# A token tower on one core: the projection stage by pairs, convolution in the products, and C products behind the feed

## The chip, the core and the metric

The kernel runs on one core of a Trainium2 chip. The metric is the device time of the whole program in microseconds (us), lower is better. The engines are PE (TensorE, matmuls), DVE (VectorE), ACT (ScalarE), POOL (GpSimd) and SP (SyncE, which issues most DMAs).

## The reference, cut to what matters

A tower of two layers over 32 sequences of 512 tokens, 64 columns each: an embedding, a state-space block with a Fourier mixer, an expert layer, graph attention and a second expert layer. The diff touches the state-space block:

```
h = layernorms(x);  xm, res = split(h @ w_in)                    # 128 columns each
xc = silu(causal_conv4(xm) + conv_b)                            # u in the kernel
dt, B, C = split(xc @ w_xproj)                                   # 4, 48, 48 columns
delta = softplus(dt @ w_dt + b_dt)
decay = exp(delta*A);  guard from the reversed cumsum of delta   # per state n of 48
y = sum_n C_n * guard_n * scan(decay_n, delta*u*B_n) + u*D
x = x + (y * silu(res)) @ w_out;  then the Fourier mixer
```

## The kernel before, in words

Stages run one after another: `embed`, `mamba_inputs` (from line 451; the projection stage), `selective_scan` (from line 697), `expert_ffn`, `edge_attention`, `gelu_experts`. Between stages everything is drained. Inside a stage each engine has its own written program, and counters (semaphores) order them. `Slots` makes a software pipeline: slot k of each engine's program works on item k, k + 1, k - 1 or k - 2, and a `Fori` loop repeats the unrolled slots.

**Projection stage**, one slot per sequence, 32 of them. POOL copies a sequence's tokens into `cur` (L520). PE turns them with four transposes (L539), DVE copies them to `mT` (L592), PE makes `xm` and `res` (L554, L555). DVE does the causal convolution as one product and three multiply-adds (L572, L576). ACT makes the gate and u with Silu (L639, L644). PE makes dt (4 rows) and B and C (96 rows) from u (L547, L548), DVE copies dt (L599), PE spreads it with `w_dt` (L561). ACT and DVE make softplus as max(x, 0) + ln(1 + exp(-|x|)) (L631, L633, L635 on ACT, L588 and L605 on DVE). B and C are split into three bf16 parts: ACT copies the rows (L649) and the high part (L651), DVE subtracts (L609), ACT makes the middle part (L653), DVE the low part (L611). DVE makes the suffix sum `after` by a scan (L615), POOL the product `du` (L525). SP stores gate, u, delta, after, du, c and bc to DRAM (L664), seven DMAs a sequence. Exp, Ln and Silu lie in three function tables, and ACT loads one ahead of each change (ACT_TABLE_LOAD).

**Scan stage**, one slot per pair of sequences (16), each with 48 states n in an inner, unrolled loop. For each n: PE spreads B_n over 128 partitions (L890 into `ps_b`, two buffers), DVE multiplies by du (`feed`, L1248), DVE scans (L1254, into one of 4 buffers `h`), ACT makes decay (L1141) and guard (L1147; 6 buffers each, three states of one kind and then three of the other because the tables differ), POOL multiplies h by guard into `hg` (L1173; one buffer for each place in a trio of states). Then comes the product with C_n into `ch` (6 buffers): two states of each trio on POOL, with C rows that SP loads broadcast from DRAM (L1180, L848), the third on DVE in two halves, with C_n spread by PE into the one bank `ps_c` (L1264, L890). PE adds `ch` into `ps_y` through the identity (L920). The work of the previous pairs is hung on fixed places n of the current one (`mixer`): DVE takes y at n = 7 (`take_y`, L1218), and the output products and the Fourier mixer follow on PE and ACT up to n = 57. PE's first y products of a pair come in slot 7 and wait for `take_y`. The order of each engine's queue is fixed by hand:

```
vec, slot n:  weight(half of an earlier third state), feed(n), mixer steps, scan(n)
pe, slot n:   b_item(n+1), y_item(n-6), c_item(a half), mixer steps
pool, trio:   multiply(n), weight(n-2), multiply(n+1), weight(n), multiply(n+2)
```

## Time and profile before

| what | us |
|---|---|
| median of 3 runs | 6427.01 (6412.55 to 6427.42) |
| the profiled execution's own time | 6411.4 |
| its span | 6409.6 |
| PE busy | 4782.6 (75%) |
| DVE busy | 4940.1 (77%) |
| ACT busy | 4065.9 (63%) |
| POOL busy | 3406.9 (53%) |
| mean granted clock of PE | 0.901 |

The shares are means over stages with different limits. The projection stage lies between 596 and 916 us of the span, the scan stage between 946 and about 4180 us. A granted clock of 1.0 is PE's upper level, 2.4 GHz, and 0.5 its lower, 1.2 GHz. In a row of windows the engines stand in the order PE, PE's weight loads, DVE, ACT, POOL, each with busy us and the count of instructions, then the granted clock, the mean busy share of the 16 DMA engines and GB/s. A timeline row has its start, its duration, the engine, the line and the operation with output and inputs; an f32 matmul is recorded as two instructions (x2).

### The profile page before, as it was taken

The page shows a single profiled execution, that of the slowest core. Times are in us where ns is not written, and L with a number is a line of the kernel's source. Part 1 is how long each engine was busy: PE and PEld are TensorE (multiplying, and loading weights), DVE is VectorE, ACT ScalarE, POOL GpSimd, SP SyncE. Part 2 cuts the span into 40 slices and gives each one's busy share as a digit, 9 for nine tenths or more (in the row PEclk, how much of TensorE's full clock was granted, in tenths as well). Part 3 has the DMA queues.
Part 4 walks back from the last instruction along what each step waited for, and adds up shares of the span by engine and source line. Part 5 has one row for each costly group of instructions (what it writes and reads, how often), then busy time and mean ns, then how long its engine had stood idle before and what let it go on. Part 6 is the DMA issues. An engine that isn't in the chain of part 4 may idle for free. (4 is left out here: it accounts for less than half of the span.)

```text
span 6409.6 us, 71860 instructions
## 1 busy us (share of the span) xinstructions
PE 4782.6 (75%) x17025; PEld 2063.9 (32%) x17025; DVE 4940.1 (77%) x5030; ACT 4065.9 (63%) x4637; POOL 3406.9 (53%) x1763
## 2 busy tenths in 40 slices
PE   8902856678777787777877777757965999999568
PEld 5500212233333333333333333342321333333423
DVE  6788869999999999999999999533235777786543
ACT  2212878888888888888888888533541556566334
POOL 4413129999999999999999999600001000000000
PEclk9999659999999999999999999958985999999589
DMA  3301553333233323233332332100002222221000
GB/s 64 55 28 57 181 171 107 108 110 101 97 108 109 110 100 108 98 109 107 103 108 97 109 107 97 51 28 3 0 1 81 68 68 68 67 68 40 0 13 16
DMA packets 214277, 499.87 MB, mean 78 GB/s; under 512 B 51891, under 2 KB 97032, under 8 KB 208336
## 3 DMA queue, kind: packets, MB, share of 16 engines
q1 hardware_dynamic: 203168, 482.03, 23.5%
q0 software_dynamic: 6272, 9.98, 1.3%
q10 hardware_dynamic: 4508, 4.31, 0.2%
q8 instruction: 104, 1.70, 0.1%
q14 instruction: 225, 1.84, 0.1%
HBM read 394.75 MB, written 101.47 MB: 77 GB/s over the span
## 5 line engine op out<-in xcount | busy, mean ns | idle before, releaser
L1173 POOL TENSOR_TENSOR scan_hg<-scan_h,scan_guard 128x1024 f32<-128x1024 f32 x768 | 1803.7, 2355 | 153.3 <-DVE scan_ch L1264 75.6
L1254 DVE TENSOR_TENSOR_SCAN scan_h<-scan_decay,scan_ps_b 128x1024 f32<-128x1024 f32 x768 | 1756.0, 2286 | 92.9 <-DVE scan_ps_b L1248 0.5
L920 PE MATMUL scan_ps_y<-scan_ch,ident 128*128 128x512 f32 x3072 | 1533.1, 624 | 24.5 <-issue 13.9
L1180 POOL TENSOR_TENSOR scan_ch<-scan_hg,scan_c_rows 128x1024 f32<-128x1024 f32 x512 | 1207.2, 2358 | 0.0
L890 PE MATMUL scan_ps_b<-scan_bc,scan_sel 96*128 96x512 bf16 x1536 | 471.9, 389 | 773.2 <-DVE scan_h L1254 719.9
L1141 ACT ACTIVATE scan_decay<-scan_delta,scan_A 128x1022 f32<-128x1022 f32 x768 | 840.7, 1140 | 249.2 <-DVE scan_h L1254 233.3
L1147 ACT ACTIVATE scan_guard<-scan_after,scan_bias,scan_A 128x1024 f32<-128x1024 f32 x768 | 903.4, 1232 | 68.0 <-POOL scan_hg L1173 64.2
L1248 DVE TENSOR_TENSOR scan_ps_b<-scan_du,scan_ps_b 128x1024 f32<-128x1024 f32 x768 | 934.5, 1217 | 1.3 <-PE scan_ps_b L890 1.3
L2176 DVE TENSOR_REDUCE attn_peaks<-attn_ps_row 128x1 f32<-128x512 f32 x1024 | 656.8, 686 | 234.4 <-PE attn_ps_row L2021 218.1
L920 PEld LDWEIGHTS scan_ps_y<-scan_ch,ident 128*128 128x128 f32 x3072 | 604.5, 198 | 569.4 <-issue 468.5
L2146 ACT ACTIVATE attn_probs<-attn_ps_col 128x1024 f32<-128x1024 f32 x512 | 522.1, 1022 | 408.3 <-PE attn_ps_col L2031 408.2
L1381 POOL COPY moe_route_cur<-moe_T 128x256 f32 x32 | 12.8, 400 | 1204.0 <-SPq L1363 1136.4
L890 PEld LDWEIGHTS scan_ps_b<-scan_bc,scan_sel 96*128 96x128 bf16 x1536 | 107.2, 97 | 1226.8 <-issue 1221.9
L1264 DVE TENSOR_TENSOR scan_ch<-scan_hg,scan_ps_c 128x512 f32<-128x512 f32 x512 | 340.0, 664 | 87.6 <-PE scan_ps_c L890 76.4
L2021 PE MATMUL attn_ps_row<-attn_ks,attn_qs 75*128 75x512 bf16 x1024 | 369.2, 419 | 38.6 <-DMA attn_ks<-scratch_k 15.1
L2031 PE MATMUL attn_ps_col<-attn_qs,attn_ks 78*128 78x512 bf16 x1024 | 325.4, 401 | 34.6 <-DMA attn_qs<-scratch_peak 34.5
L1141 ACT ACT_TABLE_LOAD x255 | 327.2, 1283 | 16.5 <-issue 12.2
L1147 ACT ACT_TABLE_LOAD x256 | 328.4, 1283 | 4.5
L2043 PE MATMUL attn_ps_o<-attn_probs,attn_values 128*32 128x512 f32 x2048 | 295.5, 652 | 1.5 <-ACT attn_probs L2146 1.5
L1770 DVE TENSOR_TENSOR ffn_h<-ffn_h,ffn_ps_g 128x512 f32<-128x512 f32 x64 | 44.0, 688 | 283.4 <-ACT ffn_h L1745 283.4
L539 PE MATMUL pre_ps_m<-ident,pre_cur 128*64 128x128 f32 x128 | 29.6, 377 | 300.3 <-POOL pre_cur L520 300.0
L1622 POOL COPY ffn_x<-ffn_xT 128x512 f32 (+1 forms) x32 | 19.6, 613 | 361.7 <-PE ffn_ps L1640 313.9
(373 smaller groups left out, 6967.3 us busy)
## 6 DMA issues: line engine op xcount, KB each, us to landing
scan_c_rows<-scratch_c SPq DMA_DIRECT2D x512, 512.0 KB, 3.7
scratch_q<-attn_parts SPq DMA_DIRECT2D x96, 192.0 KB, 3.0
attn_qs<-scratch_q SPq DMA_DIRECT2D x32, 576.0 KB
attn_ks<-scratch_k SPq DMA_DIRECT2D x96, 192.0 KB
scratch_bc<-pre_parts SPq DMA_DIRECT2D x32, 288.0 KB, 3.4
target<-in_L_attn_edge_index SPq DMA_DIRECT2D x32, 256.0 KB, 3.5
scratch_gate<-pre_gate SPq DMA_DIRECT2D x32, 256.0 KB, 2.1
scratch_u<-pre_u SPq DMA_DIRECT2D x32, 256.0 KB, 2.3
```

The source lines that it names most:

```text
L890: return nc.tensor.matmul(dst, sel[:, n % PART, :], bc[p][:, n // PART, q, :], start=True, stop=True)
L920: last = nc.tensor.matmul(ps_y[:, q, :], w["ident"][:], ch[n % LAG][:, q, :], start=n == 0, stop=n == DST - 1)
L1141: nc.scalar.activation(decay[n % RING][:, :, 1:], delta[k % 2][:, :, 1:], ACT.Exp, scale=A[:, n:n + 1]).then_inc(decayed, 1)
L1147: nc.scalar.activation(guard[n % RING][:], after[k % 2][:], ACT.Sigmoid, scale=A[:, n:n + 1], bias=bias[:]).then_inc(guarded, 1)
L1173: nc.gpsimd.tensor_tensor(hg[n % TRIO][:], h[n % H_RING][:], guard[n % RING][:], ALU.mult).then_inc(multiplied, 1)
L1180: nc.gpsimd.tensor_tensor(ch[n % LAG][:], hg[n % TRIO][:], c_rows[c_slot(n)][:], ALU.mult).then_inc(pool_weighted, 1)
L1248: vec.tensor_tensor(ps_b[n % 2][:], du[k % 2][:], ps_b[n % 2][:], ALU.mult).then_inc(fed, 1)
L1254: vec.tensor_tensor_scan(h[n % H_RING][:].rearrange("p s t -> p (s t)"), decay[n % RING][:].rearrange("p s t -> p (s t)"), ps_b[n % 2][:]. ...
L1264: vec.tensor_tensor(ch[n % LAG][:, q, :], hg[n % TRIO][:, q, :], ps_c[:], ALU.mult).then_inc((half_weighted, vec_weighted)[q], 1)
L2021: nc.tensor.matmul(ps_row[n % 2][:], qs[m][0:PEAK, h, c * P:(c + 1) * P], ks[m][0:PEAK, h, :], start=True, stop=True).then_inc(row_scored, 1)
L2146: nc.scalar.activation(probs[quad][:, h, c:c + 2, :], ps_col[n % 2][:], ACT.Exp).then_inc(powered, 1)
L2176: vec.tensor_reduce(peaks[k % UNROLL][:, n:n + 1], ps_row[n % 2][:], AX.X, ALU.max).then_inc(row_maxed, 1)
```

## The change

The projection stage works on pairs of sequences (16 slots). PE turns both sequences of a pair at once into `ps_m`, and DVE copies each twice into `m`, the second copy one column later, so that the 128 partitions hold the tokens at two lags. The convolution is folded into two weight tiles, `late` and `later` (w_in times the taps), and PE makes the convolved value with two products into `ps_xm`; `res` stays one product. `w_dtin` and `w_dt` are multiplied once into `w_delta`, so that delta's input is one product of u. DVE copies the B and C rows; POOL does both subtractions of the split; `du` moves from POOL to DVE. Silu, Exp and Ln are each called for both sequences of a pair in a row. Each of the seven stores covers two sequences. In the scan stage the third place of a trio gets a second `hg` buffer (`hg_of`), POOL's multiply waits for the C product of two trios back in place of one, and DVE issues `feed(n)` ahead of the C product in place of behind it.

```diff
+            (w_in[0:D, :], w["L0_attn_w_in"]), (w_in[D:P, :], w["L0_attn_w_in"]),
...
+            (w_dtin[:], w["dt_in_rows"]), (w_dt[:], w["L0_attn_w_dt"]),
+            (taps[:].rearrange("p k d -> p (k d)"), w["conv_rows"].to_broadcast([P, CONV * DIN])),
...
+        pair_shape = [DIN, 2, L]
+        late, later = s.one("late", [P, DIN]), s.one("later", [P, DIN])
...
+        cur = s.two("cur", [P, C, 2, D])
+        m = s.two("m", [P, L + 2])
+        u, gate, delta = s.two("u", pair_shape), s.two("gate", pair_shape), s.two("delta", pair_shape)
...
+        parts, rows = s.two("parts", [2 * DST, 3, 2, L], BF16), s.two("rows", [2 * DST, 2, L])
...
+        ps_m, ps_bc = s.bank("ps_m", [P, L]), s.bank("ps_bc", [2 * DST, L])
+        ps_xm, ps_res, ps_d = s.banks("ps_xm", [DIN, L]), s.banks("ps_res", [DIN, L]), s.banks("ps_d", [DIN, L])
...
+            def copy(i, k):
+                wait(pool, turned, before(i, k - 1))
+                nc.gpsimd.tensor_copy(cur[k % 2][:].rearrange("p c q d -> p q c d"),
+                                      rows3(T, before(i, k) * (2 * C), 2 * C).rearrange("p (q c) d -> p q c d", q=2)
+                                      ).then_inc(cur_ready, 1)
+            def slot(i, k):
+                if k == -1:
+                    copy(i, 0)
+                if live(i, k + 2):
+                    copy(i, k + 2)
+                if live(i, k - 1):
+                    for q in range(2):
+                        wait(pool, mid, seq(i, k - 1, q + 1))
+                        nc.gpsimd.tensor_tensor(parts[(k - 1) % 2][:, 2, q, :], rest[q][:], parts[(k - 1) % 2][:, 1, q, :],
+                                                ALU.subtract).then_inc(split, 1)
+                if live(i, k):
...
+                    for q in range(2):
+                        wait(pool, high, seq(i, k, q + 1))
...
+                        nc.gpsimd.tensor_tensor(rest[q][:], rows[p][:, q, :], parts[p][:, 0, q, :],
+                                                ALU.subtract).then_inc(rest_ready, 1)
...
+            def turn(i, k):
+                wait(pe, cur_ready, through(i, k))
+                wait(pe, m_ready, seq(i, k, 0))
...
+                for c in range(C):
+                    last = nc.tensor.transpose(ps_m[:, c * P:(c + 1) * P],
+                                               cur[k % 2][:, c, :, :].rearrange("p q d -> p (q d)"), w["ident"][:])
+                last.then_inc(turned, 1)
+            def project(i, k, q):
+                wait(pe, m_ready, seq(i, k, q + 1))
...
+                nc.tensor.matmul(ps_xm[q][:], late[:], m[q][:, 2:], start=True, stop=False)
+                nc.tensor.matmul(ps_xm[q][:], later[:], m[q][:, 0:L], start=False, stop=True).then_inc(convolved, 1)
+                nc.tensor.matmul(ps_res[q][:], w_in[0:D, DIN:], m[q][0:D, 2:], start=True, stop=True).then_inc(projected, 1)
+            def spread_bc(i, k, q):
+                wait(pe, u_ready, seq(i, k, q + 1))
+                wait(pe, rows_ready, seq(i, k, q))
...
+                nc.tensor.matmul(ps_bc[:], w_bc[:], u[k % 2][:, q, :], start=True, stop=True).then_inc(bc_done, 1)
+            def spread_dt(i, k, q):
+                wait(pe, u_ready, seq(i, k, q + 1))
...
+                nc.tensor.matmul(ps_d[q][:], w_delta[:], u[k % 2][:, q, :], start=True, stop=True).then_inc(dt_spread, 1)
...
-                    nc.gpsimd.tensor_tensor(du[k % 2][:], delta[k % 2][:], u[(k - 2) % UNROLL][:],
-                                            ALU.mult).then_inc(du_ready, 1)
...
+                    turn(i, k + 1)
+                if live(i, k):
+                    spread_bc(i, k, 0)
+                    spread_dt(i, k, 0)
                 if live(i, k + 1):
+                    project(i, k + 1, 0)
+                if live(i, k):
+                    spread_bc(i, k, 1)
+                    spread_dt(i, k, 1)
                 if live(i, k + 1):
+                    project(i, k + 1, 1)
...
-                vec.tensor_scalar(conv[:], xm[:], taps[:, CONV - 1:CONV], None, ALU.mult).then_inc(tap_done, step.up())
-                for tap in range(CONV - 2, -1, -1):
-                    lag = CONV - 1 - tap
-                    wait(vec, tap_done, step.value)
-                    done = vec.scalar_tensor_tensor(conv[:, lag:], xm[:, 0:L - lag], taps[:, tap:tap + 1],
-                                                    conv[:, lag:], ALU.mult, ALU.add)
...
+                if live(i, k - 1):
+                    for q in range(2):
+                        wait(vec, dt_spread, seq(i, k - 1, q + 1))
...
+                        vec.wait_ge(abs_ready, past(seq(i, k - 1, q + 1)))
+                        vec.tensor_scalar(size[q][:], ps_d[q][:], dt_b[:], 0.0, ALU.add, ALU.max).then_inc(size_ready, 1)
                 if live(i, k + 1):
+                    for q in range(2):
+                        wait(vec, turned, through(i, k + 1))
+                        wait(vec, projected, seq(i, k, q + 1) if live(i, k) else 0)
...
+                        nc.vector.tensor_copy(m[q][0:D, 2:], ps_m[q * D:(q + 1) * D, :])
+                        nc.vector.tensor_copy(m[q][D:P, 3:], ps_m[q * D:(q + 1) * D, 0:L - 1]).then_inc(m_ready, 1)
                 if live(i, k):
...
+                    for q in range(2):
+                        wait(vec, bc_done, seq(i, k, q + 1))
...
+                        nc.vector.tensor_copy(rows[p][:, q, :], ps_bc[:]).then_inc(rows_ready, 1)
                 if live(i, k - 1):
                     p = (k - 1) % 2
+                    for q in range(2):
+                        wait(vec, softened, seq(i, k - 1, q + 1))
+                        wait(vec, size_ready, seq(i, k - 1, q + 1))
...
+                        vec.tensor_tensor(delta[p][:, q, :], size[q][:], soft[q][:], ALU.add).then_inc(delta_ready, 1)
+                    for q in range(2):
+                        wait(vec, delta_ready, seq(i, k - 1, q + 1))
...
+                        vec.tensor_tensor(du[p][:, q, :], delta[p][:, q, :], u[p][:, q, :], ALU.mult).then_inc(du_ready, 1)
+                    for q in range(2):
...
+                        vec.tensor_tensor_scan(after[p][:, q, L - 2::-1], ones[:, 0:L - 1], delta[p][:, q, L - 1:0:-1],
+                                               0.0, ALU.mult, ALU.add).then_inc(after_ready, 1)
...
+            for half, (a, b) in enumerate(((CONV - 1, CONV - 3), (CONV - 2, CONV - 4))):
+                at = slice(half * D, (half + 1) * D)
+                vec.tensor_tensor(late[at, :], w_in[at, 0:DIN], taps[at, a, :], ALU.mult)
+                vec.tensor_tensor(later[at, :], w_in[at, 0:DIN], taps[at, b, :], ALU.mult).then_inc(consts, 1)
...
+                if live(i, k - 1):
+                    for q in range(2):
+                        wait(act, dt_spread, seq(i, k - 1, q + 1))
...
+                        nc.scalar.activation(soft[q][:], ps_d[q][:], ACT.Abs, bias=dt_b[:]).then_inc(abs_ready, 1)
                 if live(i, k):
...
+                    for q in range(2):
+                        wait(act, convolved, seq(i, k, q + 1))
...
+                        nc.scalar.activation(u[p][:, q, :], ps_xm[q][:], ACT.Silu, bias=conv_b[:]).then_inc(u_ready, 1)
+                        wait(act, projected, seq(i, k, q + 1))
...
+                        nc.scalar.activation(gate[p][:, q, :], ps_res[q][:], ACT.Silu).then_inc(gated, 1)
                 if live(i, k - 1):
+                    for q in range(2):
+                        wait(act, abs_ready, seq(i, k - 1, q + 1))
+                        nc.scalar.activation(soft[q][:], soft[q][:], ACT.Exp, scale=-1.0).then_inc(exp_ready, 1)
+                    for q in range(2):
+                        wait(act, exp_ready, seq(i, k - 1, q + 1))
+                        nc.scalar.activation(soft[q][:], soft[q][:], ACT.Ln, bias=1.0).then_inc(softened, 1)
+                if live(i, k):
...
+                    for q in range(2):
+                        wait(act, rows_ready, seq(i, k, q + 1))
...
+                        nc.scalar.activation(parts[p][:, 0, q, :], rows[p][:, q, :], ACT.Copy).then_inc(high, 1)
+                    for q in range(2):
+                        wait(act, rest_ready, seq(i, k, q + 1))
+                        nc.scalar.activation(parts[p][:, 1, q, :], rest[q][:], ACT.Copy).then_inc(mid, 1)
...
                 if live(i, k):
+                    save("u", i, k, u_ready, u[p][:], "u")
+                    save("gate", i, k, gated, gate[p][:], "gate")
+                    save("c", i, k, rows_ready, rows[p][DST:, :, :], "rows")
                 if live(i, k - 1):
+                    save("bc", i, k - 1, split, parts[o][:], "bc")
+                    save("delta", i, k - 1, delta_ready, delta[o][:], "delta")
+                    save("after", i, k - 1, after_ready, after[o][:], "after")
+                    save("du", i, k - 1, du_ready, du[o][:], "du")
...
-        hg = [s.one(f"hg{k}", pair_shape) for k in range(TRIO)]
+        hg = [s.one(f"hg{k}", pair_shape) for k in range(TRIO + 1)]
...
+        def hg_of(n):
+            return hg[n % TRIO + (n // TRIO % 2 if on_vec(n) else 0)]
...
                 if on_vec(n):
-                    pool.wait_ge(vec_weighted, done(vec_item(i, k, n) - 1))
+                    pool.wait_ge(vec_weighted, done(vec_item(i, k, n) - 2))
                 else:
                     pool.wait_ge(pool_weighted, done(pool_item(i, k, n) - 2))
                 pool.wait_ge(scanned, done(item(i, k, n)))
-                nc.gpsimd.tensor_tensor(hg[n % TRIO][:], h[n % H_RING][:], guard[n % RING][:],
+                nc.gpsimd.tensor_tensor(hg_of(n)[:], h[n % H_RING][:], guard[n % RING][:],
                                         ALU.mult).then_inc(multiplied, 1)
...
                     for n in range(DST):
+                        feed(i, k, n)
                         if n % TRIO == 2 and n > 2:
                             weight(i, k, n - TRIO, 0)
                         elif n % TRIO == 0 and n > 3:
                             weight(i, k - 1, DST - 1 - TRIO, 1)
                         elif n in (2, 3) and live(i, k - 1):
                             weight(i, k - 1, DST - 1, n - 2)
-                        feed(i, k, n)
```

## Rows read from the trace of the kernel before

**Rows 1.** Windows: projection stage, then scan; busy us by engine, clock, DMA share, GB/s

```profile
596.00:916.00 320.00, 268.04 (x448) 69.60 (x448) 252.02 (x355) 270.97 (x351) 52.39 (x64) 0.68 0.52 183
...
1500.00:3500.00 2000.00, 1546.12 (x4591) 676.45 (x4590) 1886.63 (x1355) 1664.54 (x1717) 1907.08 (x820) 0.96 0.31 105
```

**Rows 2.** ACT lines 649 and 639: ns min/median/max, first and last start

```profile
L649 ACT ACTIVATE pre_bc_rows<-pre_ps_bc x32: 573/580/582, 613.4 to 904.9; 96x512 f32<-96x512 f32 x32
...
L639 ACT ACT_TABLE_LOAD  x31: 1283/1283/1283, 596.1 to 895.7; - x31
```

**Rows 3.** Windows: one stretch of 20 us in the projection stage

```profile
721.00:741.00 20.00, 20.00 (x28) 5.36 (x28) 16.94 (x25) 17.23 (x23) 3.20 (x4) 0.50 0.52 176
```

**Rows 4.** DVE timeline, scan stage: start, us, line, operation

```profile
2045.34 0.66 DVE L1264 TENSOR_TENSOR scan_ch<-scan_hg,scan_ps_c 128x512 f32<-128x512 f32 x1
2045.92 1.22 DVE L1248 TENSOR_TENSOR scan_ps_b<-scan_du,scan_ps_b 128x1024 f32<-128x1024 f32 x1
2047.27 2.29 DVE L1254 TENSOR_TENSOR_SCAN scan_h<-scan_decay,scan_ps_b 128x1024 f32<-128x1024 f32 x1
2049.47 0.66 DVE L1264 TENSOR_TENSOR scan_ch<-scan_hg,scan_ps_c 128x512 f32<-128x512 f32 x1
...
2057.16 0.66 DVE L1264 TENSOR_TENSOR scan_ch<-scan_hg,scan_ps_c 128x512 f32<-128x512 f32 x1
```

**Rows 5.** POOL timeline, scan stage, one trio apart

```profile
2045.03 2.36 POOL L1180 TENSOR_TENSOR scan_ch<-scan_hg,scan_c_rows 128x1024 f32<-128x1024 f32 x1
...
2056.74 2.37 POOL L1180 TENSOR_TENSOR scan_ch<-scan_hg,scan_c_rows 128x1024 f32<-128x1024 f32 x1
```

**Rows 6.** Line 1218 (take_y) over the whole span

```profile
L1218 DVE SCALAR_TENSOR_TENSOR scan_y<-scan_y,scan_skip,scan_ps_y x16: 1272/1272/1281, 1167.2 to 4123.5; 128x1024 f32<-128x1024 f32 x16
```

**Rows 7.** Groups, 1500 to 3500 us: count, busy, mean ns, idle before, releasers

```profile
L1173 POOL TENSOR_TENSOR scan_hg<-scan_h,scan_guard 128x1024 f32<-128x1024 f32 x486 | 1141.6, 2356 | 92.9 <-DVE scan_ch L1264 45.3 <-DVE scan_h L1254 24.8 <-PE scan_ps_y L920 7.6
...
L1264 DVE TENSOR_TENSOR scan_ch<-scan_hg,scan_ps_c 128x512 f32<-128x512 f32 x324 | 215.2, 664 | 55.1 <-PE scan_ps_c L890 44.0 <-issue 11.1
```

**Rows 8.** DVE timeline, slots 7 and 8 of a pair

```profile
2151.46 1.21 DVE L1248 TENSOR_TENSOR scan_ps_b<-scan_du,scan_ps_b 128x1024 f32<-128x1024 f32 x1
2152.58 0.41 DVE L1233 TENSOR_TENSOR scan_out<-scan_ps_f,scan_r 128x256 f32<-128x256 f32 x1
...
2159.97 0.69 DVE L1264 TENSOR_TENSOR scan_ch<-scan_hg,scan_ps_c 128x512 f32<-128x512 f32 x1 [3.59 <-PE scan_ps_c L890]
```

**Rows 9.** Groups of the projection stage, DVE and PE

```profile
L615 DVE TENSOR_TENSOR_SCAN pre_after<-pre_ones,pre_delta 128x511 f32<-128x511 f32 x32 | 38.7, 1211 | 0.0
...
L539 PE MATMUL pre_ps_m<-ident,pre_cur 128*64 128x128 f32 x128 | 29.6, 377 | 300.3 <-POOL pre_cur L520 300.0
...
L588 DVE TENSOR_SCALAR pre_size<-pre_ps_delta,pre_dt_b 128x512 f32<-128x512 f32 x32 | 23.2, 726 | 0.1
...
L592 DVE COPY pre_mT<-pre_ps_m 64x512 f32<-64x512 f32 x32 | 21.5, 673 | 7.9 <-PE pre_ps_m L539 7.9
...
L605 DVE TENSOR_TENSOR pre_delta<-pre_size,pre_soft 128x512 f32<-128x512 f32 x32 | 21.5, 671 | 2.4 <-ACT pre_soft L635 2.4
```

**Rows 10.** Line 525 (du on POOL) over the stage

```profile
L525 POOL TENSOR_TENSOR pre_du<-pre_delta,pre_u x32: 1260/1262/2232, 622.2 to 912.6; 128x512 f32<-128x512 f32 x32
```

**Rows 11.** PE timeline, two projections, at the lower and the upper level

```profile
606.13 1.91 PE L555 MATMUL pre_ps_res<-pre_mT,pre_w_in 64*128 64x512 f32 x2
...
613.13 1.02 PE L555 MATMUL pre_ps_res<-pre_mT,pre_w_in 64*128 64x512 f32 x2
```

**Rows 12.** Timeline of DVE and POOL near the end of the projection stage

```profile
912.56 1.22 DVE L615 TENSOR_TENSOR_SCAN pre_after<-pre_ones,pre_delta 128x511 f32<-128x511 f32 x1
912.61 2.23 POOL L525 TENSOR_TENSOR pre_du<-pre_delta,pre_u 128x512 f32<-128x512 f32 x1 [5.54 <-DVE pre_delta L605]
```

**Rows 13.** PE timeline, scan stage: y product, C selection

```profile
2046.00 1.88 PE L920 MATMUL scan_ps_y<-scan_ch,ident 128*128 128x512 f32 x4
2047.72 0.38 PE L890 MATMUL scan_ps_c<-scan_bc,scan_sel 96*128 96x512 bf16 x1
```

More of the change, by code:

```diff
@@ L479, in mamba_inputs @@
         s = Stage(nc, ctx, "pre")
-        cur = s.two("cur", [P, C, D])
-        mT = s.one("mT", [D, L])
-        conv = s.one("conv", [DIN, L])
-        UNROLL = 4
-        u = [s.one(f"u{p}", [DIN, L]) for p in range(UNROLL)]
-        gate, delta = s.two("gate", [DIN, L]), s.two("delta", [DIN, L])
-        after, du, ones = s.two("after", [DIN, L]), s.two("du", [DIN, L]), s.one("ones", [DIN, L])
-        parts, bc_rows = s.two("parts", [2 * DST, 3, L], BF16), s.two("bc_rows", [2 * DST, L])
@@ L501, in mamba_inputs @@
+        abs_ready, exp_ready, softened = (s.counter(n) for n in ("abs_ready", "exp_ready", "softened"))
+        delta_ready, after_ready, du_ready = (s.counter(n) for n in ("delta_ready", "after_ready", "du_ready"))
         x_saved = s.counter("x_saved")
-        in_dram = {name: s.counters(f"{name}_saved") for name in ("gate", "bc", "rows", "delta", "after", "du")}
-        u_saved = [s.counter(f"u_saved{p}") for p in range(UNROLL)]
+        saved = {name: s.counters(f"{name}_saved") for name in ("gate", "u", "bc", "rows", "delta", "after", "du")}
@@ L606, in slot @@
-                if live(i, k - 1):
-                    wait(vec, high, through(i, k - 1))
-                    wait(vec, split, before(i, k - 1))
-                    vec.tensor_tensor(rest[:], ps_bc[:], parts[p][:, 0, :], ALU.subtract).then_inc(rest_ready, 1)
-                    wait(vec, mid, through(i, k - 1))
-                    vec.tensor_tensor(parts[p][:, 2, :], rest[:], parts[p][:, 1, :], ALU.subtract).then_inc(split, 1)
-                if live(i, k - 2):
-                    wait(vec, delta_ready, through(i, k - 2))
-                    is_saved(vec, "after", i, k - 2)
-                    vec.tensor_tensor_scan(after[k % 2][:, L - 2::-1], ones[:, 0:L - 1], delta[k % 2][:, L - 1:0:-1],
-                                           0.0, ALU.mult, ALU.add).then_inc(after_ready, 1)
@@ new lines, in _ @@
+            vec.memset(ones[:], 1.0)
+            for p in range(2):
+                last = vec.memset(after[p][:, :, L - 1:L], 0.0)
+            last.then_inc(consts, 1)
+            for half, (a, b) in enumerate(((CONV - 1, CONV - 3), (CONV - 2, CONV - 4))):
+                at = slice(half * D, (half + 1) * D)
+                vec.tensor_tensor(late[at, :], w_in[at, 0:DIN], taps[at, a, :], ALU.mult)
+                vec.tensor_tensor(later[at, :], w_in[at, 0:DIN], taps[at, b, :], ALU.mult).then_inc(consts, 1)
@@ L636, in slot @@
-                if live(i, k):
-                    wait(act, projected, through(i, k))
-                    is_saved(act, "gate", i, k)
-                    nc.scalar.activation(gate[k % 2][:], ps_res[k % 2][:], ACT.Silu).then_inc(gated, 1)
-                    wait(act, convolved, through(i, k))
-                    wait(act, xdbl, before(i, k - 1))
-                    wait(act, du_ready, before(i, k - 3))
-                    wait(act, u_saved[k % UNROLL], pipe.round_of(i, k) * 16)
-                    nc.scalar.activation(u[k % UNROLL][:], conv[:], ACT.Silu, bias=conv_b[:]).then_inc(u_ready, 1)
@@ L645, in slot @@
-                if live(i, k - 1):
-                    q = (k - 1) % 2
-                    wait(act, xdbl, through(i, k - 1))
-                    is_saved(act, "rows", i, k - 1)
-                    nc.scalar.activation(bc_rows[q][:], ps_bc[:], ACT.Copy).then_inc(rows_ready, 1)
-                    is_saved(act, "bc", i, k - 1)
-                    nc.scalar.activation(parts[q][:, 0, :], ps_bc[:], ACT.Copy).then_inc(high, 1)
-                    wait(act, rest_ready, through(i, k - 1))
-                    nc.scalar.activation(parts[q][:, 1, :], rest[:], ACT.Copy).then_inc(mid, 1)
+                if live(i, k - 1):
+                    for q in range(2):
+                        wait(act, dt_spread, seq(i, k - 1, q + 1))
+                        wait(act, delta_ready, seq(i, k - 2, q + 1) if live(i, k - 2) else 0)
+                        nc.scalar.activation(soft[q][:], ps_d[q][:], ACT.Abs, bias=dt_b[:]).then_inc(abs_ready, 1)
```

192 lines of the change are left out of this document (74 added, 118 removed).

## The prediction

> **What bounds the kernel now.** I read the busy shares by slice first, then the windows of the two stages that the diff touches, then each stage's groups and its timeline. The projection stage lasts 320 us (596 to 916), the scan stage sixteen pairs of 197 us (below). In the projection window no engine is full: PE is busy 268 us, ACT 271, DVE 252, at a granted clock of 0.68 [rows 1]. The beat is one sequence per 9.40 us, (904.9 - 613.4) / 31 [rows 2]. ACT is busy 270.97 / 32 = 8.47 us of it, 3 x 1.283 us of that table loads [rows 1, 2], and most of its remainder is the hand-over of the bf16 split to DVE and back. So the stage runs at ACT's pace, with PE close behind, since PE stands at the lower of its levels (1.2 GHz) for stretches. [rows 3] shows one of 20 us, PE busy for all of it and still at 0.50.
>
> In the scan stage the reader is to see two engines nearly tied. DVE runs a trio of states in 2057.16 - 2045.34 = 11.82 us without a gap [rows 4]. POOL runs its five products in 2056.74 - 2045.03 = 11.71 us [rows 5]. A pair of sequences takes (4123.5 - 1167.2) / 15 = 197.1 us [rows 6]; the last of these 16 rows lies in the tail, so this is good to a few tenths. DVE's account of a pair is 16 x 11.82 = 189.1, plus waits ahead of its C products, 55.1 us in the 2,000 us window or 5.4 a pair [rows 7], plus 2.6 left for the small steps of the mixers. POOL's is 16 x 11.71 + 2.36 for the gate product = 189.7; the rest is waiting, of which 45.3 us in 2,000 (4.5 a pair) is for DVE's C product to free hg [rows 7]. The largest single wait is at slots 7 and 8: take_y follows the sum at 2152.58, PE's two queued y products wait for it, the C selection comes after them, and DVE waits 3.59 us [rows 8]. So DVE sets the pace, and when it stalls, POOL stalls with it through hg.
>
> **The projection part, per pair.** ACT keeps every activation but the two row copies (0.58 each [rows 2]) and does three table loads a pair instead of six: 2 x 8.47 - 3 x 1.283 - 2 x 0.58 = 11.9 us. DVE has 2 sizes, 4 m copies, 2 row copies, 2 delta, 2 du, 2 suffix scans: 2 x 0.726 + 6 x 0.673 + 4 x 0.67 + 2 x 1.211 = 10.6 us [rows 9], with du at delta's price; the convolution, dts copy and two split subtractions are gone. POOL has four subtractions at 1.26 us, the price of its old du product [rows 10], and a copy: below 6 us. PE's count stays: two convolution products, res, bc, delta per sequence, so ten per pair, as before, but one turn instead of two. At the clock mix of before that is 2 x 268.04 / 32 = 16.75 less a turn, 29.6 / 32 = 0.9 [rows 1, 9]: 15.8 us. At the upper level a product takes 1.02 us, at the lower 1.91 [rows 11]: 10 to 11 us or about 20. DMA moves 3.4 MB a pair; it moved 183 GB/s at a share of 0.52 [rows 1] and would need 210 in 16 us, with runs twice as long, so I cost it at nothing.
>
> The cycle is not the longest sum alone. High part (ACT), rest (POOL), mid part (ACT) is a chain at the end of each ACT slot: with 1.26 us for rest against 0.63 for a conversion, ACT stands some 1.4 us. PE must reach the second bc product before that chain, after the first bc, dt and a three-product project; at the upper level it does, at the lower it comes some 4 us too late (six products of 0.9 us more, less 1 to spare). Then there is DVE against POOL: the POOL product that started at 912.61, beside DVE's suffix scan at 912.56, took 2.23 us where the median is 1.26, and it ended one full 1.26 us after the scan's end [rows 10, 12]. Now delta, du and the suffix scans (5.1 us) meet the rest subtractions in the same part of the slot. I charge 1.2 us for one such block in the chain. Sum: 11.9 + 1.4 + 1.2 + 0.5 for PE coming late = 15.0, and PE's own 15.8 at the old clock mix; I take 16.0. Bounds: 14.2 (neither blocks nor low clock) and 20 (low level throughout). Sixteen of them are 256, plus 25 for fill and drain (a pair's first turn and projection at low level, some 9 us; the last pair's softplus, delta, du and suffix scans and its stores, some 14; weights folded ahead, four small products and one matmul, 2, bounded by 0 and 3). That is 281 against 319: **-38 us**, between -67 and +26.
>
> The Trainium skill, SBUF — State Buffer, section "Who interferes with whom", says that a VectorE instruction with two SBUF inputs contends with a GpSimd instruction that reads SBUF, the second to issue being held until the first ends. The trace agrees in the one pair of rows just read; taken at its word for every overlap it is a rival below.
>
> **The scan part.** Before, an item with a C product runs product, feed, scan in 2049.47 - 2045.34 = 4.13 us; of that feed to scan is 1.35, scan to the next 2.20, product to feed 0.58 [rows 4]. Feed to an independent instruction is 2152.58 - 2151.46 = 1.12 [rows 8]. With the product between feed and scan the item is 1.12 + 0.58 + 2.20 = 3.90, because the product fills the time in which the scan waited for the feed's own signal. That saves 0.23 twice a trio: 11.36 us. A pair on DVE is then 16 x 11.36 + 2.6, plus 1.1 for the waits without a releaser (11.1 us in 2,000 [rows 7], once per loop turn), plus what is left at slot 8, 3.59 - 1.12 = 2.5: 188.0. That is below POOL's 189.7, so **POOL becomes the bound**. Its hg wait goes, because a trio's third product now alternates between two buffers and needs the C product of two trios back. DVE can be ahead by about two items (its product n - 3 needs POOL's multiply), some 7 us, enough to cover both 2.5 and 2.3. POOL has its own loop turn, hidden in waits of up to 1.2 us now: 0.6 a pair. Sum 190.3; I take 191.0 for small waits. Bounds 190.3 and 197.1. Nothing is queued behind a new wait: the extra buffer needs no load, and SP's queue is unchanged. Fifteen pairs x 6.1 = 91.5, and the first, which has no mixer beside it, 16 x 0.11 = 1.8: **-93 us**.
>
> **Sum.** -38 - 93 = -131. The profiled execution's 6411.4 us becomes 6280. The median of the runs, 6427.0, stands 15.6 above it; carried over, the forecast is 6296 us.
>
> **Rivals.**
> (a) PE stands at the lower level throughout the projection stage. For it: [rows 3]. Against it: the two convolution products and the folded delta product fill 128 rows and 128 columns, where before one had 4 rows and one 4 columns, and the scan's full products run at 0.96 [rows 1]. 16 x 20 + 25 = 345, +26; 6427 + 26 - 93 = 6360.
> (b) DVE and POOL take turns for all their two-input work: 5.1 + 5.0 us in series, with both rest subtractions held in the chain: cycle 17.8, 310 us in all, -9; 6325.
> (c) ACT's cycle with neither block nor late PE: 14.2, -67; 6267.
> (d) The scan does not get faster: POOL waits as long for something else (guard, c rows, h), so that the edit does not do what it says. Against it: in [rows 7] the C product is the largest releaser. 6427 - 38 = 6389.
> (e) Slower than before. PE works in order, and its selection for the second half waits for the first half's product, which now comes after the feed: 1.12 + 0.66 = 1.78 us after the scan's end. PE gets there at 2047.72, 2.4 us after 2045.34 [rows 4, 13], so 0.6 is spare, and DVE wants the half another 2.3 us later than it is there. If the half product is more than 2.9 us late (held, say, by POOL's multiply), each of 16 halves costs up to a feed, 1.22: 16 x 16 x 1.22 = +312, no gain beside it; 6427 + 312 - 38 = 6701.
> (f) (a) and (d) together: no change.
>
> **How the numbers follow.** Chances: forecast 0.58, (c) 0.12, (b) 0.10, (a) 0.09, (d) 0.07, (e) 0.02, (f) 0.02. A measurement of this kernel can tell about 0.3%, 19 us. Faster by more than that: all but (e) and (f), less 0.01 for the edges, 0.95; within it 0.03; slower 0.02. The range 6240 to 6370 takes in (a), (b), (c) and the bounds; (d), (e), (f) and the forecast's edges, 0.2 together, are left out. Range and chances lean on the scan part, which alone is worth over 1%.
>
> **What would show it.** Projection: pair beat near 16 us, one table load of each kind per pair, PE clock above 0.7, POOL subtractions of over 2 us where they meet DVE's delta, du or suffix scans. Scan: feed, product, scan in 3.90 us; POOL products back to back at 11.71 a trio; pair period near 191; no wait of POOL for the C product; DVE's idle time now ahead of products, waiting for POOL. I am wrong if the pair period stays over 194, if POOL idles over 3 us a pair, or if the projection stage is over 300 us long.

## The result, and the profile after

The changed kernel takes 6262.3 us (median of 5 runs, 6258.5 to 6274.2), the kernel before 6424.8 (5 runs): a ratio of 0.9755, interval 0.9740 to 0.9769. Forecast: 6296, range 6240 to 6370. The profiled execution took 6259.8, span 6258.0, against 6409.6.

Three lines say where the time went: the start of the scan stage (line 1182, decay), take_y (line 1259), and the beat of the projection stage (line 664, Abs, twice a pair). Each gives min/median/max in ns and the first and last start in us. The two windows behind them have the columns of [rows 1].

```profile
L1182 ACT ACTIVATE scan_decay<-scan_delta,scan_A x768: 1127/1132/1152, 921.0 to 3934.9; 128x1022 f32<-128x1022 f32 x192
```

```profile
L1259 DVE SCALAR_TENSOR_TENSOR scan_y<-scan_y,scan_skip,scan_ps_y x16: 1270/1272/1281, 1133.5 to 3979.1; 128x1024 f32<-128x1024 f32 x16
```

```profile
L664 ACT ACTIVATE pre_soft<-pre_ps_d,pre_dt_b x32: 667/671/687, 621.3 to 877.0; 128x512 f32<-128x512 f32 x32
```

```profile
596.00:856.00 260.00, 184.40 (x371) 67.98 (x372) 154.91 (x208) 169.02 (x243) 116.79 (x77) 0.82 0.53 195
1500.00:3500.00 2000.00, 1578.88 (x4741) 701.50 (x4739) 1937.19 (x1410) 1727.53 (x1796) 1981.45 (x853) 0.96 0.33 110
```

| stretch of the span | before | after | difference |
|---|---|---|---|
| start to first decay | 946.5 | 921.0 | -25.5 |
| first decay to first take_y | 220.7 | 212.5 | -8.2 |
| 15 pair periods | 2956.3 (197.1 each) | 2845.6 (189.7) | -110.7 |
| last take_y to the end | 2286.1 | 2278.9 | -7.2 |

The four add to -151.6, the difference of the spans. The last row is no gain: in the other kernels below that stretch came out between 2269 and 2302 us, whatever had been edited.

The projection stage beats at (877.0 - 0.6 - 621.3) / 15 = 17.0 us a pair (0.6 is the second Abs), where 16.0 was forecast. Its PE clock rose from 0.68 to 0.82. PE is now busy 184.40 x 17.0 / 260 = 12.1 us of a beat, DVE 10.1, ACT 11.05, POOL 7.6 (the last with the time in which it was held, below): nobody is full, and the beat is a chain. ACT's groups of 600 to 856 us say which waits are in it (count | busy, mean ns | idle time before, releaser):

```profile
L673 ACT ACTIVATE pre_u<-pre_ps_xm,pre_conv_b 128x512 f32<-128x512 f32 x30 | 20.7, 688 | 10.9 <-PE pre_ps_xm L566 10.7
...
L691 ACT ACTIVATE pre_parts<-pre_rows 96x512 bf16<-96x512 f32 x29 | 17.9, 622 | 26.7 <-DVE pre_rows L622 26.6
L694 ACT ACTIVATE pre_parts<-pre_rest 96x512 bf16<-96x512 f32 x28 | 17.4, 622 | 48.4 <-POOL pre_rest L540 48.4
```

Per pair that is 48.4 / 14 = 3.5 us for POOL's rest, 1.8 for the B and C rows, which PE makes late, and 0.7 for xm; with 11.05 of work, 17.05. The largest of these waits in the timeline, with all engines in one fence:

```profile
700.22 1.28 DVE L632 TENSOR_TENSOR pre_delta<-pre_size,pre_soft 128x512 f32<-128x512 f32 x2
...
701.04 4.85 POOL L540 TENSOR_TENSOR pre_rest<-pre_rows,pre_parts 96x512 f32<-96x512 f32 x1 [0.84 <-ACT pre_parts L691]
...
701.42 1.28 DVE L637 TENSOR_TENSOR pre_du<-pre_delta,pre_u 128x512 f32<-128x512 f32 x2
...
702.62 2.33 DVE L641 TENSOR_TENSOR_SCAN pre_after<-pre_ones,pre_delta 128x511 f32<-128x511 f32 x2
...
705.93 0.63 ACT L694 ACTIVATE pre_parts<-pre_rest 96x512 bf16<-96x512 f32 x1 [4.44 <-POOL pre_rest L540]
```

POOL's subtraction, 1.15 us when free, took 4.85. It started under the second delta and ended at 705.89, 0.94 us after DVE's last suffix scan (704.95). DVE ran delta, du and suffix scans without a gap, and POOL was held for all that was left of that run, 3.7 us, not for one instruction.

Not every pair went so. Two pairs earlier POOL got in at an instruction's end, and DVE was held in its place:

```profile
665.35 1.15 POOL L540 TENSOR_TENSOR pre_rest<-pre_rows,pre_parts 96x512 f32<-96x512 f32 x1 [8.11 <-ACT pre_parts L691]
667.13 1.54 POOL L540 TENSOR_TENSOR pre_rest<-pre_rows,pre_parts 96x512 f32<-96x512 f32 x1 [0.62 <-ACT pre_parts L691]
667.58 2.65 DVE L637 TENSOR_TENSOR pre_du<-pre_delta,pre_u 128x512 f32<-128x512 f32 x2
...
679.83 1.15 POOL L540 TENSOR_TENSOR pre_rest<-pre_rows,pre_parts 96x512 f32<-96x512 f32 x1 [6.56 <-ACT pre_parts L691]
...
699.05 1.16 POOL L540 TENSOR_TENSOR pre_rest<-pre_rows,pre_parts 96x512 f32<-96x512 f32 x1 [8.11 <-ACT pre_parts L691]
...
716.78 1.15 POOL L540 TENSOR_TENSOR pre_rest<-pre_rows,pre_parts 96x512 f32<-96x512 f32 x1 [8.11 <-ACT pre_parts L691]
```

The time from one pair's first rest subtraction to the next pair's is that pair's own beat. Of the second to the fifteenth pair, 14 in all, ten had a subtraction of 4.85 to 5.1 us (the second in nine of them, the first in one) and beats of 17.1 to 19.2 (17.73 from 699.05 to 716.78), 18.3 in the mean; one took 3.74, with a beat of 16.5; three took 1.5 to 1.7, with beats of 14.5 to 14.6 (14.48 from 665.35 to 679.83). What decides who gets in at an instruction's end is not shown: the subtraction started 0.82 us after delta's start in the fence above and 0.78 us after it here.

The Trainium skill (SBUF — State Buffer, "Who interferes with whom") says that VectorE's instructions with two SBUF inputs contend with GpSimd's reads and, of a port taken by one engine, that the other is blocked for the whole instruction. The trace agrees on the block (4.85 against 1.15). On its length the measurement decides: read strictly, the rule lets POOL go on behind the delta under which it started, and here and in most other pairs it was held through the four instructions of du and suffix scans as well.

PE's lateness shows in its bc and delta products, the first sequence's and then the second's:

```profile
692.12 1.99 PE L573 MATMUL pre_ps_bc<-pre_u,pre_w_bc 128*96 128x512 f32 x2 [6.06 <-ACT pre_u L673]
693.90 1.88 PE L580 MATMUL pre_ps_d<-pre_u,pre_w_delta 128*128 128x512 f32 x2
...
698.48 1.10 PE L573 MATMUL pre_ps_bc<-pre_u,pre_w_bc 128*96 128x512 f32 x2
699.41 1.02 PE L580 MATMUL pre_ps_d<-pre_u,pre_w_delta 128*128 128x512 f32 x2
```

PE had been idle for 6.06 us; the granted clock was 0.50 from 691 to 694 us and 1.00 from 697 to 703. The two products at the lower level took 0.89 and 0.86 us longer than the same two at the upper, and the second bc product, which ACT's row copy waits for, stands behind them in PE's queue.

In the scan stage the new order reads, on DVE:

```profile
2004.70 1.21 DVE L1289 TENSOR_TENSOR scan_ps_b<-scan_du,scan_ps_b 128x1024 f32<-128x1024 f32 x1
2005.82 0.68 DVE L1305 TENSOR_TENSOR scan_ch<-scan_hg,scan_ps_c 128x512 f32<-128x512 f32 x1
2006.41 2.28 DVE L1295 TENSOR_TENSOR_SCAN scan_h<-scan_decay,scan_ps_b 128x1024 f32<-128x1024 f32 x1
2008.61 1.21 DVE L1289 TENSOR_TENSOR scan_ps_b<-scan_du,scan_ps_b 128x1024 f32<-128x1024 f32 x1
...
2016.06 1.21 DVE L1289 TENSOR_TENSOR scan_ps_b<-scan_du,scan_ps_b 128x1024 f32<-128x1024 f32 x1
...
2090.12 0.69 DVE L1305 TENSOR_TENSOR scan_ch<-scan_hg,scan_ps_c 128x512 f32<-128x512 f32 x1 [2.77 <-PE scan_ps_c L931]
```

The item takes 2008.61 - 2004.70 = 3.91 us and the trio 2016.06 - 2004.70 = 11.36, where [rows 4] had 4.13 and 11.82; the wait at slot 8 is 2.77 where [rows 8] had 3.59. The groups of 1500 to 3500 us, against [rows 7]:

```profile
L1214 POOL TENSOR_TENSOR scan_hg<-scan_h,scan_guard 128x1024 f32<-128x1024 f32 x505 | 1184.2, 2359 | 18.6 <-DVE scan_h L1295 5.4
...
L1305 DVE TENSOR_TENSOR scan_ch<-scan_hg,scan_ps_c 128x512 f32<-128x512 f32 x336 | 227.6, 677 | 32.8 <-PE scan_ps_c L931 31.2 <-POOL scan_hg L1214 1.5
...
L1265 DVE TENSOR_SCALAR scan_mean<-scan_mean 128x8 f32<-128x8 f32 x11 | 15.4, 1396 | 0.4
```

POOL's idle time fell from 92.9 to 18.6 us, DVE's before its C products from 55.1 to 32.8. POOL is busy 1981.45 us for 853 products, 2.323 each: 81 a pair make 188.2, and 1.8 of waiting makes the 189.7 nearly whole. DVE is busy 183.7 us of a period; of its 6 us of idle time, 3.1 are the wait for PE's C selection.

### The profile page after: what moved, and what is told of

Read it like the earlier page. It is cut to its first block and busy times, and to the rows that moved or that the text cites. A ratio compares the mean times of both kernels' runs of the same rounds, so it can differ in the third digit from the quotient of the medians.

```text
span 6258.0 us, 70757 instructions
## 1 busy us (share of the span) xinstructions
PE 4666.2 (75%) x16963; PEld 2065.6 (33%) x16963; DVE 4827.8 (77%) x4907; ACT 3976.3 (64%) x4557; POOL 3479.9 (56%) x1783
## 5 line engine op out<-in xcount | busy, mean ns | idle before, releaser
L961 PE MATMUL scan_ps_y<-scan_ch,ident 128*128 128x512 f32 x3072 | 1508.0, 615 | 26.1 <-issue 14.3
L1188 ACT ACTIVATE scan_guard<-scan_after,scan_bias,scan_A 128x1024 f32<-128x1024 f32 x768 | 918.4, 1235 | 305.1 <-POOL scan_hg L1214 301.6
```

Source lines behind the costliest of these rows:

```text
L961: last = nc.tensor.matmul(ps_y[:, q, :], w["ident"][:], ch[n % LAG][:, q, :], start=n == 0, stop=n == DST - 1)
L1188: nc.scalar.activation(guard[n % RING][:], after[k % 2][:], ACT.Sigmoid, scale=A[:, n:n + 1], bias=bias[:]).then_inc(guarded, 1)
```

## The experiments

All ratios are to the kernel before, run on the same chip; the runs were on several chips, so kernels are compared by ratio and not by us. "Changed" is the changed kernel. The period is the last start less the first of take_y, divided by 15.

**The two halves apart.** In e1 the projection stage is as before; in e2 the scan stage is.

```diff
 e1, on the kernel before:           (e2: the changed kernel without these)
-        hg = [s.one(f"hg{k}", pair_shape) for k in range(TRIO)]
+        hg = [s.one(f"hg{k}", pair_shape) for k in range(TRIO + 1)]
...
-                    pool.wait_ge(vec_weighted, done(vec_item(i, k, n) - 1))
+                    pool.wait_ge(vec_weighted, done(vec_item(i, k, n) - 2))
...
+                        feed(i, k, n)
                         if n % TRIO == 2 and n > 2:
...
-                        feed(i, k, n)
```

> The projection stage of before with the scan stage of the change. Theory: the two parts add, and the scan part carries most. By the traces of before and after, first decay to last scan went from 3151 to 3033 us, so I expect -118 to -126: about 6300 us, pair period 189.7 us, projection stage as before (beat 9.40 us). Rival: part of the scan's gain comes from the new projection stage (the larger runs in DRAM that it leaves, or its timing): then this stays above 6320.

> The projection stage of the change with the scan stage of before. Theory: beat 17.0 us a pair, stage 25 us shorter, pair period 197.1 as before: about 6400 us. Rival (the forecast's own size, 16.0 a pair, -38): 6387. If POOL's held subtraction is a matter of this stage alone, its line shows the same 4.85 us for the second rest subtraction as in the changed kernel.

Measured: e1 6293.7 us, 0.9809 (0.9796 to 0.9822), period 189.3. e2 6394.8, 0.9965 (0.9952 to 0.9979), period 197.7. The product, 0.9775, is that of both at once (0.9755) within the intervals, so the parts add and neither needs the other. The scan part is worth 122 us and the projection part 21, where the forecast had 93 and 38: each sized wrongly, in opposite directions. In e2 the second rest subtraction takes 4.85 us in most pairs too, so the hold does not come from the new scan stage.

**The two edits of the scan part apart.** e3 has the second hg buffer and the looser wait alone, e4 the order alone, on the kernel before.

```diff
 e3
-        hg = [s.one(f"hg{k}", pair_shape) for k in range(TRIO)]
+        hg = [s.one(f"hg{k}", pair_shape) for k in range(TRIO + 1)]
...
-                    pool.wait_ge(vec_weighted, done(vec_item(i, k, n) - 1))
+                    pool.wait_ge(vec_weighted, done(vec_item(i, k, n) - 2))
 e4
+                        feed(i, k, n)
                         if n % TRIO == 2 and n > 2:
...
-                        feed(i, k, n)
```

> Of the scan part the second hg buffer alone, C product ahead of the feed as before. Theory (DVE sets the pace, POOL only waits because DVE is late): DVE's trio stays 11.82 us and its waits for PE's C selection stay, so the gain is small, 0 to -15 us, 6410 to 6425, though POOL's wait for the C product is gone. Rival (POOL's wait for the buffer feeds back into the ring): at least half of the scan's gain, below 6365.

> Of the scan part the order alone, feed ahead of the C product, one hg buffer per place. Theory: DVE's trio falls to 11.36 us and its waits for the C selection shrink by 1.12 us each, POOL becomes the bound and has to wait some for the buffer at slot 8 and at the loop's turn: -85 to -115 us, 6310 to 6340. Rival (the order is worth nothing without the buffer, as POOL waits for the later product): above 6390.

Measured: e3 6422.5, 1.0006 (0.9995 to 1.0018), period 197.7. e4 6292.3, 0.9812 (0.9799 to 0.9825), period 189.7. The buffer is worth nothing, alone or beside the order (e4 and e1 are the same within the intervals), and the order is worth everything. e4 gained 124 us, more than the 85 to 115 expected of it: that POOL would have to wait for the single buffer did not come true. POOL's multiply in e3 and in e4, 1500 to 3500 us:

```profile
L1177 POOL TENSOR_TENSOR scan_hg<-scan_h,scan_guard 128x1024 f32<-128x1024 f32 x485 | 1139.8, 2356 | 99.8 <-DVE scan_h L1258 73.1 <-PE scan_ps_y L924 10.7
```

```profile
L1177 POOL TENSOR_TENSOR scan_hg<-scan_h,scan_guard 128x1024 f32<-128x1024 f32 x505 | 1183.7, 2358 | 18.8 <-DVE scan_ch L1268 5.5
```

In e3 the wait for the C product (45.3 us in [rows 7]) is gone, and POOL idles as long as ever (99.8 against 92.9), now for DVE's scan: the named releaser was only the last of DVE's late results. In e4 that wait fell to 5.5 with the single buffer, since DVE no longer comes late.

**How long POOL is held.** Three ways to part POOL's rest subtractions from DVE's run. e5 lets du wait for them, e6 makes them on DVE between delta and du, e7 gives du back to POOL, behind them. The loops over the two sequences are left out here.

```diff
 e5, on the changed kernel
                         if q == 0:
                             is_saved(vec, "du", i, k - 1)
+                            if live(i, k):
+                                wait(vec, rest_ready, seq(i, k, 2))
 e6, on the changed kernel: in VectorE's program, after delta; taken out of POOL's
+                        vec.tensor_tensor(rest[q][:], rows[r][:, q, :], parts[r][:, 0, q, :],
+                                          ALU.subtract).then_inc(rest_ready, 1)
 e7, on the changed kernel: in POOL's program, after rest; taken out of VectorE's
+                        nc.gpsimd.tensor_tensor(du[o][:, q, :], delta[o][:, q, :], u[o][:, q, :], ALU.mult).then_inc(du_ready, 1)
```

> The changed kernel, but DVE waits with its two du products and two suffix scans until POOL has done both rest subtractions. Theory (POOL's second rest subtraction is held by DVE's two-input instructions, 4.85 us where it takes 1.15, and ACT's middle part, the next pair's Abs and Silu wait for it): the second subtraction is held by the delta products alone (under 2 us), the beat falls from 17.0 to about 14.5 us a pair, -35 to -42 us: 6220 to 6227. Rival (PE coming late sets the beat): the beat stays at 16.5 or more, less than -8 us. Rival 2 (DVE then ends too late for the next pair's sizes and m copies): the beat rises.

> The changed kernel, but the two rest subtractions are made by DVE, between delta and du. Theory: no POOL instruction stands in the chain any more, only the low-part subtractions, which nothing waits for; beat about 14.5 us, -35 to -42 us: 6220 to 6227, as the run with du put behind. Rival (DVE's count of instructions sets the beat, so another 1.4 us on it costs): at 17 or above.

> The changed kernel, but du is made by POOL again, behind the rest subtractions. Theory (the hold lasts as long as DVE's unbroken run of two-input instructions): that run is two delta products and two suffix scans, 3.6 us in place of 4.9, so the second rest subtraction takes 3.4 to 3.7 us in place of 4.85 and the beat falls by about 1.2 us: -15 to -20 us, 6243 to 6248. Rival (a hold of one instruction at most, the length coming from something else): its duration stays at 4.85.

Measured:

| kernel | us | ratio | beat | POOL's second rest, most pairs |
|---|---|---|---|---|
| changed | 6262.3 | 0.9755 (0.9740 to 0.9769) | 17.0 | 4.85 |
| e5 | 6239.4 | 0.9733 (0.9715 to 0.9750) | 15.9 | 1.47 |
| e6 | 6223.4 | 0.9699 (0.9680 to 0.9717) | 14.5 | none |
| e7 | 6271.3 | 0.9772 (0.9754 to 0.9790) | 16.85 | 3.65 |

The line of Abs in e6, which gives its beat, (836.6 - 0.6 - 617.9) / 15:

```profile
L665 ACT ACTIVATE pre_soft<-pre_ps_d,pre_dt_b x32: 666/670/689, 617.9 to 836.6; 128x512 f32<-128x512 f32 x32
```

With the hold gone and DVE's work longer by two instructions, the beat falls by 2.5 us, which is the fall in ACT's wait for rest (3.5 to 16.7 / 16 = 1.0 a pair). The subtraction is also shorter on DVE (0.68 us against 1.15), so this run alone does not part the hold from the engine. The changed kernel's own pairs do: the three in which POOL was not held beat at 14.5 with the subtraction on POOL, the same as e6, though DVE was held in them. So the hold cost 3.8 us in a held pair (18.3 against 14.5), its own 3.7, and 2.5 us a pair in the mean. With e11 below, from which it does not differ, e6 is the fastest version found that computes the whole reference: 0.9699 against 0.9755, the intervals apart.

e5 gained less than the -35 to -42 us expected of it, and its timeline shows why:

```profile
695.87 1.47 POOL L540 TENSOR_TENSOR pre_rest<-pre_rows,pre_parts 96x512 f32<-96x512 f32 x1 [2.30 <-ACT pre_parts L693]
...
697.48 2.53 DVE L639 TENSOR_TENSOR pre_du<-pre_delta,pre_u 128x512 f32<-128x512 f32 x2 [1.15 <-POOL pre_rest L540]
697.86 3.15 POOL L533 TENSOR_TENSOR pre_parts<-pre_rest,pre_parts 96x512 bf16<-96x512 f32 x2
699.93 3.28 DVE L643 TENSOR_TENSOR_SCAN pre_after<-pre_ones,pre_delta 128x511 f32<-128x511 f32 x2
```

Rest is free, but du and the suffix scans now meet POOL's low-part subtractions, and DVE is held: 2.53 us for 1.28 and 3.28 for 2.33, 2.2 us lost (POOL's two take 3.15 for 2.26). The hold goes both ways; this edit moved most of it to the other engine.

In e7 the shorter DVE run gives the shorter hold:

```profile
699.22 1.28 DVE L639 TENSOR_TENSOR pre_delta<-pre_size,pre_soft 128x512 f32<-128x512 f32 x2
...
700.04 3.65 POOL L540 TENSOR_TENSOR pre_rest<-pre_rows,pre_parts 96x512 f32<-96x512 f32 x1 [0.79 <-ACT pre_parts L694]
700.42 2.32 DVE L644 TENSOR_TENSOR_SCAN pre_after<-pre_ones,pre_delta 128x511 f32<-128x511 f32 x2
```

1.20 us less, about the two du instructions' time (1.28), and the subtraction again ends 0.95 us after DVE's last scan: the length of the hold follows DVE's run. But the beat fell by only 0.15, and the total not at all, where -15 to -20 us had been expected. The trace gives a part of the reason: a held pair beat at 17.5 us in the mean, 0.8 less than in the changed kernel, but 12 of the 14 pairs were held fully and not ten. Why more of them were is not shown.

**Which engine bounds the scan now.** e8 makes the gate product for 8 of 512 columns of each sequence (the rest of the gating is left out), e9 makes half of each third state's C product (the other half counts as zero), e10 does both.

```diff
 e8
-                nc.gpsimd.tensor_tensor(y[:], y[:], gate[:], ALU.mult).then_inc(y_gated, 1)
+                nc.gpsimd.tensor_tensor(y[:, :, 0:8], y[:, :, 0:8], gate[:, :, 0:8], ALU.mult).then_inc(y_gated, 1)
 e9
-                vec.tensor_tensor(ch[n % LAG][:, q, :], hg_of(n)[:, q, :], ps_c[:],
+                vec.tensor_tensor(ch[n % LAG][:, q, 0:L // 2], hg_of(n)[:, q, 0:L // 2], ps_c[:, 0:L // 2],
...
+            for k in (TRIO - 1, LAG - 1):
+                vec.memset(ch[k][:], 0.0)
```

> The changed kernel with POOL's product of y and the gate cut to 8 of 512 columns of each sequence (most of the gating is left out). Theory (POOL is the bound of the scan stage now): each pair is 2.0 to 2.3 us shorter, -30 to -36 us: 6226 to 6232. Rival (DVE or PE sets the pair's length): less than -10 us.

> The changed kernel with the C product of each trio's third state made for 256 of the 512 columns (the other half of that product is left out and counts as zero). DVE is lighter by 32 half products of some 0.3 us less, 9 to 10 us a pair; POOL's work is as it was. Theory (the two engines are tied, each at about 190 us a pair): POOL keeps the period, 188.5 to 189.7, and the total is 0 to 20 us under the changed kernel's 6262, so 6242 to 6262. Rival (after the change DVE alone sets the pace and POOL has slack): the period falls by the whole 9 to 10 us, to about 180, and the total to 6105 to 6125.

> The half C product of the run before together with the gate product made for 8 of 512 columns only (both are left out of the computation for the rest). Theory (tied): neither alone gives anything, the two together do: POOL falls from 189.7 to 187.4 a pair, DVE to about 180, so the period is 187.4 to 188.2 and the total 24 to 37 us under 6262, 6225 to 6238. Rival (something that neither engine's own work sets, such as the sum and take_y chain on PE, holds the period at 189.5): no gain here either, 6255 to 6265.

| kernel | us | ratio | period | POOL idle before multiply, of 2000 us |
|---|---|---|---|---|
| changed | 6262.3 | 0.9755 (0.9740 to 0.9769) | 189.7 | 18.6 |
| e8 | 6270.6 | 0.9771 (0.9753 to 0.9790) | 190.2 | 51.0 |
| e9 | 6267.0 | 0.9751 (0.9734 to 0.9767) | 189.3 | 13.2 |
| e10 | 6223.0 | 0.9693 (0.9675 to 0.9711) | 187.5 | 18.9 |

POOL's multiply in e8, and DVE's C product in e9, 1500 to 3500 us:

```profile
L1214 POOL TENSOR_TENSOR scan_hg<-scan_h,scan_guard 128x1024 f32<-128x1024 f32 x503 | 1180.2, 2357 | 51.0 <-DVE scan_h L1295 37.9
```

```profile
L1305 DVE TENSOR_TENSOR scan_ch<-scan_hg,scan_ps_c 128x256 f32<-128x256 f32 x338 | 139.8, 413 | 88.6 <-POOL scan_hg L1214 49.3 <-PE scan_ps_c L931 39.2
```

A lighter POOL waits for DVE's scan, so the expectation for e8, that POOL alone is the bound, was wrong. A lighter DVE waits for POOL's hg. Neither is faster; both lighter give 2.2 us a pair, about the gate product's time (2.36). The engines are tied. On DVE's side this is its work together with its waits for PE's C selection; no run takes those waits away alone.

**Scaling of the mean on ACT.** On e6: DVE's 128x8 scaling, moved to ACT. It took 1.40 us in the mean in the changed kernel and 1.19 in e6.

```diff
-                vec.tensor_scalar(mean[:], mean[:], -1.0 / D, None, ALU.mult).then_inc(meant, 1)
...
+                nc.scalar.activation(mean[:], mean[:], ACT.Copy, scale=-1.0 / D).then_inc(meant, 1)
```

> The version with the rest subtractions on VectorE (6223 us, pair period 189.3), and in the scan stage the scaling of the 128x8 mean moved from DVE, where POOL's products held it for 1.40 us in the mean, to ACT, where a 128x8 activation takes 0.30. Theory (tied): DVE loses 1.4 us a pair and POOL, at 189.7 of its own work, keeps the period: 6215 to 6226. Rival (DVE sets the pace alone): 16 x 1.4 = 22 us less, 6201.

Measured: 6229.4 us, 0.9697 (0.9683 to 0.9712), no different from e6; the rival's 22 us would have made it 0.9665. The period is 189.3; that of e6 is 189.9 by its own rows, and the 189.3 in the expectation was that of e5. As the tie asks, DVE alone made lighter buys nothing that can be measured.

## Why the prediction was right or wrong, by its steps

**Sum.** -131 forecast, -151.6 in the spans, of which 7.2 lie in the last stretch, where they are spread and not gain (the medians moved by 162.5). The range held it, but two errors of size cancelled in part, so some of the total's nearness is luck.

**Projection, -38: too much.** It was -25.5 in the spans and -21 in e2. Two terms of the chain's sum were mis-sized most. The one is "0.5 for PE coming late", which stands at 1.8 + 0.7 = 2.5. The prediction had both levels in view and charged for next to none of the lower one. The first two products after PE's idle time ran at the lower level, 0.89 + 0.86 = 1.75 us longer than at the upper. That this is most of PE's lateness is argued from those rows, as no run changes the clock. The other is "I charge 1.2 us for one such block in the chain". The neighbouring rows ([rows 12]) showed one DVE instruction ahead of idle time, and I took its length for the hold's; three kinds stand back to back here, and the hold was 3.7 us where it struck, 2.5 in the mean of the pairs. I also read those rows wrongly: POOL's product ended 914.84 - 913.78 = 1.06 us after the scan, not 1.26. Against these, ACT's own 11.9 was 11.05, and the plain wait of 1.4 was 1.0 (e6). The chain of 15.0 came out at 17.0, and what I had added up to 16.0 for PE's share was not PE's: it is busy 12.1, because the clock rose to 0.82. Fill and drain took some 3 us less than the 25. Rival (a) fell with the clock. Rival (b), DVE and POOL in turns, 17.8, came nearer to the beat than the forecast did; its mechanism is the one at work, though not for all of their work.

**Scan, -93: too little.** It was -118.9 in the spans. The step that held is the item of 3.90 (3.91) and the trio of 11.36, and slot 8's 2.5 (2.77). The period of 191.0 missed by 1.3, below my bound of 190.3, because POOL's price came from one trio, 11.71 ([rows 5]), where the window gives 2.326 a product (1907.08 / 820, [rows 1, 7]), so 188.4 a pair and not 189.7. The first pair, with take_y's lead into the second, gave 8.2 us where I had 1.8: I let POOL's 11.71 set it, but without a mixer beside it DVE's gain of 0.46 a trio came through, 16 x 0.46 = 7.4; that this is the reason is argued, not shown.

**"Its hg wait goes, because a trio's third product now alternates between two buffers": wrong.** It goes because DVE is in time (e4); the buffer alone does nothing (e3). I read the releaser as a cause. The gain was counted from DVE's shorter trio all the same, so this step cost the number little.

**"POOL becomes the bound": half right.** POOL is nearly full, but DVE with its waits for PE has the same period (e8 to e10). Of the signs I had named, POOL back to back was seen; "DVE's idle time now ahead of products, waiting for POOL" was not: 31.2 of 32.8 us there wait for PE's C selection. I noted that sign beforehand and it spoke against the claim before any run did.

Rivals (d), (e) and (f) did not occur; for (e), the wait for PE's selection is 31.2 us over 336 halves, 0.09 a half.

## What to carry to other kernels

When two engines are within a per cent of each other, the releaser named in a wait is which result came last, not what to mend: take the suspected wait away alone (here it was worth nothing) before crediting it. Price an engine over a window, busy time by count of instructions, rather than from one cycle. Where GpSimd reads SBUF while VectorE has a run of instructions with two SBUF inputs, reckon with the rest of the unbroken run as its delay (ten pairs of 14 here), and with a delay of VectorE in its place where GpSimd gets in first. If such work stands in the chain, put it on the engine that is in the run anyway. And where the same code has pairs that were struck and pairs that were not, compare their beats: that prices the hold without a run.

## What the runs showed that I had not expected

The hold mostly lasts for a run of instructions: 4.85 us over delta, du and suffix scans, 3.65 with du taken out, 1.15 free. It also strikes DVE (2.53 for 1.28), and a start some hundredths of a us apart goes with one outcome or the other.

A very small DVE instruction can be held too. The scaling of the 128x8 mean takes 0.17 us at its least and had a median of 0.42 before; now:

```profile
2132.52 4.65 POOL L1214 TENSOR_TENSOR scan_hg<-scan_h,scan_guard 128x1024 f32<-128x1024 f32 x2
2132.72 2.17 DVE L1265 TENSOR_SCALAR scan_mean<-scan_mean 128x8 f32<-128x8 f32 x1
```

Issued 0.2 us after one of POOL's products, it ended when that product did (2134.89; the two products of 4.65 us meet near 2134.85). Its mean is 1.40 us here, where POOL runs back to back, and was 0.40 before, where POOL left gaps. How busy POOL is does not set it alone: in e8, where POOL idles more, the mean is 2.00, so where in POOL's product the instruction falls may count too; that is not shown. Moving it to ACT (e11) took it from DVE and gave the kernel nothing, for the reason above.
